# First gather indices of each pass loaded in the block before it, into a second index ring

**Profiler page.** How to read it: one execution, slowest core, us unless ns; L and a number is a source line. 1 busy time by engine, 2 the same in 40 slices (tenths; PEclk the granted TensorE clock), 3 DMA queues, 4 the chain that set the end, 5 groups by cost and what they waited for, 6 DMA issues and landing times. The chain is left out here.

```text
span 10497.1 us, 139928 instructions
## 1 busy us (share of the span) xinstructions
PE 6940.5 (66%) x27547; PEld 5115.6 (49%) x27548; DVE 5879.7 (56%) x15415; ACT 1849.5 (18%) x4288; POOL 7695.0 (73%) x8100
## 2 busy tenths in 40 slices
PE   6777777756555666666666665666666656666665
PEld 4666666644334444345555554444444434444443
DVE  6777777774565444467777776333333334444444
ACT  2333333333333333311111111000000000000000
POOL 4777777757777777777777775777777767777776
PEclk8888888865555555577777776555555555555555
DMA  6555555543333333333333332222222222222222
GB/s 199 142 142 142 143 142 142 142 121 85 107 103 95 93 92 92 87 84 92 92 92 92 92 92 70 62 63 62 63 63 63 62 58 67 65 66 65 67 65 65
DMA packets 843592, 979.82 MB, mean 93 GB/s; under 512 B 364800, under 2 KB 607155, under 8 KB 843205
## 3 DMA queue, kind: packets, MB, share of 16 engines
q0 software_dynamic: 284416, 637.53, 22.8%
q1 hardware_dynamic: 490673, 300.57, 10.5%
q10 hardware_dynamic: 68116, 38.21, 1.2%
HBM read 886.29 MB, written 63.62 MB: 90 GB/s over the span
## 5 line engine op out<-in xcount | busy, mean ns | idle before, releaser
L444 POOL DMA_INDIRECT c_rows<-rows,idx x3152 | 2977.2, 945 | 1045.3 <-issue 901.3
L1462 PE MATMUL bank<-c_onehot,c_rows 128*128 128x128 f32 x6304 | 2473.5, 497 | 1398.4 <-DMA c_rows<-rows,idx 1237.9
L1422 DVE TENSOR_TENSOR acc<-acc,bank 128x128 f32 x4816 | 1390.0, 289 | 3329.9 <-PE bank L1462 2817.6
L1462 PEld LDWEIGHTS bank<-c_onehot,c_rows 128*128 128x128 f32 x6304 | 1578.4, 312 | 2301.0 <-DMA c_rows<-rows,idx 1775.0
L444 POOL DMA_INDIRECT kv<-kv_rows,idx x1664 | 1572.7, 945 | 630.2 <-issue 494.6
L444 POOL DMA_INDIRECT w_rows<-rows,idx x1664 | 1611.0, 968 | 517.0 <-issue 505.1
L444 POOL DMA_INDIRECT m_rows<-rows,idx x1576 | 1496.8, 950 | 508.5 <-issue 467.2
L1462 PE MATMUL bank<-w_onehot,w_scaled 128*128 128x128 f32 x3328 | 1266.3, 494 | 846.5 <-ACT w_scaled L1438 782.0
L1462 PEld LDWEIGHTS bank<-w_onehot,w_scaled 128*128 128x128 f32 x3328 | 824.6, 310 | 1290.6 <-ACT w_scaled L1438 1122.7
L1438 ACT ACTIVATE w_scaled<-w_rows,w_weight 128x128 f32<-128x128 f32 x1664 | 663.0, 401 | 1420.1 <-DMA w_rows<-rows,idx 1094.6
L1563 PE MATMUL bank<-ident,m_rows 128*128 128x128 f32 x1576 | 433.0, 328 | 595.1 <-DMA m_rows<-rows,idx 587.0
(11 more groups left out here) (275 smaller groups left out, 6882.5 us busy)
## 6 DMA issues: line engine op xcount, KB each, us to landing
rel_wide<-rel_flat SPq DMA_DIRECT2D x208, 256.0 KB
w_a<-in_attr SPq DMA_DIRECT2D x208, 256.0 KB
m_resets<-short_start_pos SPq DMA_DIRECT2D x197, 256.0 KB
c_rows<-rows,idx POOLq DMA_INDIRECT x3152, 2.5
kv<-kv_rows,idx POOLq DMA_INDIRECT x1664, 2.8
w_rows<-rows,idx POOLq DMA_INDIRECT x1664, 2.5
m_rows<-rows,idx POOLq DMA_INDIRECT x1576, 2.5
q_win<-q_rows SPq DMA_DIRECT2D x208, 64.0 KB
```

Source lines behind the costliest of these rows:

```text
L444: pool.indirect_dma_start(ring[:, slot, :], None, table, bass.IndirectOffsetOnAxis(ap=mem.idx[:, slot:slot + 1], axis=0)).then_inc(gathers ...
L1422: nc.vector.tensor_tensor(window, window, mem.bank[bank][:, k % 4 * P:(k % 4 + 1) * P], ALU.add).then_inc(added, 1)
L1462: nc.tensor.matmul(mem.bank[bank][:, k % 4 * P:(k % 4 + 1) * P], source, onehot[:, m % 2, k, :], start=True, stop=True).then_inc(sums_read ...
```

**Timings so far.**

| what | value |
| --- | --- |
| time, median of 3 runs | 10502.97 us (10502.62 to 10503.15) |
| the profiled execution's own time | 10498.87 us |
| span of the profiled execution | 10497.1 us |
| busy: PE, DVE, ACT, POOL | 6940.5, 5879.7, 1849.5, 7695.0 us |
| GpSimd's share of the chain that ended last in the whole span | 13%, and 5% "issue" |

**Reference program.**

```python
x = _layernorm(x + attention(x, src, dst, ...))           # q[dst] . k[src], softmax over dst, sum of v[src]
x = _layernorm(x + segment_sum(x[src] * scale, dst))      # scale = edge_attr_8.sum * edge_attr_64.sum
x = _layernorm(x + relu(concat(x, segment_max(x[dst] - x[src], dst)) @ W + b))
x = _layernorm(x + conv(relu(conv(x, W1, b1)), W2, b2))   # conv: segment_sum((x @ W)[src] * norm, dst) + b
```

**Modification.** There are two index rings of the same size. A pass finds the indices of its first four batches in one of them: SyncE has loaded all 32 columns in one DMA as its last work in the block of the pass before (for the first pass, in the preparation), and has waited for them there. GpSimd doesn't wait for indices in its first four steps, and the pass's own loads begin with batch 4. After the weighted pass the list is chosen by the flag `short_ok`, for whose value SyncE now waits. The passes use rings 0, 1, 0, 1, 0.

```diff
-        self.idx = self.sb("idx", [P, RING], I32)
+        self.idx = [self.sb(f"idx{i}", [P, RING], I32) for i in range(2)]
...
+def load_first_idx(nc, mem, sp, idx, loaded, full, short=None):
+    if short is None:
+        sp.dma_start(idx[:, :], full[:, 0:RING]).then_inc(loaded, 16)
+    else:
+        with sp.If(load_flag(nc, mem.short_ok, mybir.EngineType.SP, 0)):
+            sp.dma_start(idx[:, :], short[:, 0:RING]).then_inc(loaded, 16)
+        with sp.Else():
+            sp.dma_start(idx[:, :], full[:, 0:RING]).then_inc(loaded, 16)
+    sp.wait_ge(loaded, 16)
...
             pipeline(sp, CHUNKS, 2, 3, load_and_store)
+            load_first_idx(nc, mem, sp, mem.idx[0], idx_first, src_tiles)
             for i in range(3):
                 sp.wait_ge(rows_stored[i], 32 * (CHUNKS // 3))
...
     def gather(s, i, m, on):
-        pool.wait_ge(gathers.idx_loaded[m], 16 * (i + 1))
+        wait(pool, gathers.idx_loaded[m], 16 * i)
...
-                                    bass.IndirectOffsetOnAxis(ap=mem.idx[:, slot:slot + 1], axis=0)
+                                    bass.IndirectOffsetOnAxis(ap=gathers.idx[:, slot:slot + 1], axis=0)
...
 def load_idx(mem, sp, gathers, src_tiles, s, m, used, used_per_step):
+    if isinstance(s, int) and s < 4:
+        return
     wait(sp, used, used_per_step * (s - 3))
-    sp.dma_start(mem.idx[:, 8 * m:8 * m + 8], src_tiles[:, bass.ds(8 * s, 8)]).then_inc(gathers.idx_loaded[m], 16)
+    sp.dma_start(gathers.idx[:, 8 * m:8 * m + 8], src_tiles[:, bass.ds(8 * s, 8)]).then_inc(gathers.idx_loaded[m], 16)
...
             pipeline(sp, BATCHES, 3, 4, loads)
+            load_first_idx(nc, mem, sp, mem.idx[1], next_idx, src_tiles)
...
             passed(sp, mybir.EngineType.SP, 0, loads, pairs.sync, shorten.sync if weighted else None)
+            if next_lists is not None:
+                load_first_idx(nc, mem, sp, mem.idx[1 - ring], next_idx, *next_lists)
...
             run_pass(nc, sp, mybir.EngineType.SP, 0, loads, pairs.sync, pairs.last_step, flag, early, late)
+            load_first_idx(nc, mem, sp, mem.idx[1 - ring], next_idx, *next_lists)
```

More of the change, by code:

```diff
@@ L140, with __init__ @@
 class Gathers:
-    def __init__(self, sem):
+    def __init__(self, sem, idx):
+        self.idx = idx
         self.gathered = [sem(f"gathered{i}") for i in range(RING)]
@@ L185, in prepare_and_project @@
 def prepare_and_project(nc, mem, dst_tiles, next_tiles, dst_flat, prev_flat, next_flat, first_dst, batch_last,
-                        xT, W_in, b_in, Wq, bq, Wk, bk, Wv, bv):
+                        xT, W_in, b_in, Wq, bq, Wk, bk, Wv, bv, src_tiles):
     with ExitStack() as ctx:
@@ L226, in prepare_and_project @@
         qkv_ps_ready, qkv_ready = sem("qkv_ps_ready"), sem("qkv_ready")
+        idx_first = sem("idx_first")
         block = ctx.enter_context(nc.Block())
@@ L503, in attention @@
         q_steps, add_steps, product_steps = sem("q_steps"), sem("add_steps"), sem("product_steps")
-        gathers = Gathers(sem)
+        gathers, next_idx = Gathers(sem, mem.idx[0]), sem("next_idx")
         block = ctx.enter_context(nc.Block())
@@ L1126, in __init__ @@
             sem(n) for n in ("flipped_ps", "flipped_read", "changed", "marks_ready", "checked", "wrong_ps"))
+        self.flag_made = sem("flag_made")
         self.ps_flip = (mem.bank[5], mem.bank[7])
@@ L1178, in sync @@
             sp.wait_ge(self.idx_stored, 16)
+            sp.wait_ge(self.flag_made, 1)
     def prepare_vector(self, dve):
@@ L1311, in vector @@
             dve.wait_ge(self.changed, 62)
-            nc.vector.tensor_scalar(mem.short_ok[:, :], self.total[:, :], 0.0, None, ALU.is_equal)
+            nc.vector.tensor_scalar(mem.short_ok[:, :], self.total[:, :], 0.0, None, ALU.is_equal).then_inc(self.flag_made, 1)
     def tensor(self, u):
@@ L1335, in tensor, with sum_layer @@
             nc.tensor.matmul(self.ps_flip[0][:, 0:4], mem.ones[:, :], self.wrong[:, :], start=True, stop=True).then_inc(self.wrong_ps, 1)
-def sum_layer(nc, mem, name, table, flag, early, late, stage, attr64=None, attr8=None, rows_of_edges=None):
+def sum_layer(nc, mem, name, table, flag, early, late, stage, ring, next_lists=None, attr64=None, attr8=None, rows_of_edges=None):
     weighted = attr64 is not None
@@ L1359, in sum_layer @@
         pairs = PairStage(nc, mem, ctx, sem, added, **stage)
-        gathers = Gathers(sem)
+        gathers, next_idx = Gathers(sem, mem.idx[ring]), sem("next_idx")
         shorten = Shorten(nc, mem, ctx, sem, rows_of_edges) if weighted else None
@@ L1466, in _, with min_layer @@
             passed(pe, mybir.EngineType.PE, 0, sums, pairs.tensor, shorten.tensor if weighted else None, pairs_first=True)
-def min_layer(nc, mem, table, flag, early, late, stage):
+def min_layer(nc, mem, table, flag, early, late, stage, ring, next_lists):
     with ExitStack() as ctx:
@@ L1761, in build @@
             prepare_and_project(nc, mem, t["dst_tiles"], t["next_tiles"], t["dst_flat"], t["prev_flat"], t["next_flat"], t["first_dst"],
-                                t["batch_last"], t["xT"], t["W_in"], t["b_in"], t["Wq"], t["bq"], t["Wk"], t["bk"], t["Wv"], t["bv"])
+                                t["batch_last"], t["xT"], t["W_in"], t["b_in"], t["Wq"], t["bq"], t["Wk"], t["bk"], t["Wv"], t["bv"], t["src_tiles"])
             attention(nc, mem, t["src_tiles"])
@@ L1768, in build @@
                                      SHORT_START, SHORT_DONE, False)
-        sum_layer(nc, mem, "w_", rows[0], mem.regular, full, full, dict(kind="weighted", x_from=rows[0], x_to=rows[1]),
+        lists = (full.src_tiles, short.src_tiles)
+        sum_layer(nc, mem, "w_", rows[0], mem.regular, full, full, dict(kind="weighted", x_from=rows[0], x_to=rows[1]), 1, lists,
                   t["attr64"], t["attr8"], (t["src_tiles"], t["dst_flat"], t["next_flat"]))
@@ L1772, in build @@
                   dict(kind="max", x_from=rows[1], x_to=rows[2], y_to=rows[3],
-                       w=t["W_max"][0:D, :], w_low=t["W_max"][D:2 * D, :], bias=t["b_max"], w_next=t["W1"]))
-        sum_layer(nc, mem, "c1_", rows[3], mem.short_ok, short, full, dict(kind="first_conv", y_from=rows[3], y_to=rows[4], bias=t["b1"], w_next=t["W2"]))
+                       w=t["W_max"][0:D, :], w_low=t["W_max"][D:2 * D, :], bias=t["b_max"], w_next=t["W1"]), 0, lists)
+        sum_layer(nc, mem, "c1_", rows[3], mem.short_ok, short, full, dict(kind="first_conv", y_from=rows[3], y_to=rows[4], bias=t["b1"], w_next=t["W2"]), 1, lists)
         sum_layer(nc, mem, "c2_", rows[4], mem.short_ok, short, full,
-                  dict(kind="second_conv", x_from=rows[2], y_from=rows[4], x_to=out, bias=t["b2"]))
+                  dict(kind="second_conv", x_from=rows[2], y_from=rows[4], x_to=out, bias=t["b2"]), 0)
 def kernel(**inputs):
```

**Forecast.** GpSimd's gathers were taken to set the pace within a pass. Of 18.9 us lost at five pass starts 4.2 stay, added loads cost nothing, so 14.7 us are saved: 10488.5 us, 0.14% less, range 10484 to 10497.

**After the run.** The edit hardly moved the run time (-0.13%).

The changed kernel takes 10489.92 us in the median of 20 runs (10486.03 to 10494.18); the kernel before takes 10503.47 us beside it (10500.03 to 10506.24, 20 runs). The ratio is 0.9987, 95% interval 0.9981 to 0.9993: 13.6 us less, or 0.13%. The profiled execution took 10486.54 us, with a span of 10484.8 us against 10497.1.

The account below looks back on a forecast made before the run.

Parts of the forecast that it names:

- the gathers pace a pass: Within each pass: GpSimd's gathers set the pace, so the whole pass moves forward as much as its first gather does.
- The saving of 14.7 us: Starts of the five passes: 18.9 us lost before the first gathers, less 4.2 that stay, leaves 14.7 us.
- 18.9 lost before: Before the change, from SyncE's first DMA to first gather: 2.65, 2.46, 5.49, 4.43 and 3.88 us, 18.9 in all.
- The term that stays: GpSimd's own start of each pass: 0.3 us in the first two, 1.2 in the last three, 4.2 in all.
- the added loads cost nothing: Block ends: a load of some 2.5 us fits in 8 us at convolution 1's end; other blocks alike; cost nothing.
- The forecast other side: GpSimd's stream starts slower, or gathers' gaps grow 5 ns, 40 us back, about 10528 us; slower by over 0.2%: 0.03.

**Why the prediction was right.**

**The main cause is the wait for the first indices, at the start of each of five passes, and it is gone.** From the start of the block to the first gather the five passes took 19.46 us together before and take 5.72 after, 13.74 us less, against a measured 13.55 (10503.47 to 10489.92 us, ratio 0.9987, interval 0.9981 to 0.9993). With that wait put back alone, and the second ring and the early loads kept, the kernel took 10504.33 us, 1.0001 of the kernel before. The interval allows for 7 to 20 us, so it is chance that the two agree within 0.2 us, but not that they agree in size.

**That the gathers pace a pass, so that it moves as a whole: held.** From first to last gather the five passes came to 10106.5 us before and 10108.6 after, and to between 10107.7 and 10110.3 in four other variants, in no order that follows the start. With one more index load in series at each start of the kernel before, the starts grew by 8.7 us and the median by 7.0.

**The saving of 14.7 us, as 18.9 lost before less 4.2 that stay: right in size, 1 us too high.** The term that stays was mis-sized: 5.72 us and not 4.2. It had been put at 0.3 us for the first two passes and 1.2 for the others; it measured 0.89, 0.71, 1.38, 1.54 and 1.19. The 0.3 us is the gap between one gather and the next. The first gather of a pass comes later behind GpSimd's last wait: 0.91, 0.77, 0.78, 0.80 and 0.78 us in the five passes, the same before and after. The last three passes add GpSimd's reading of the flag, 0.31 us in the convolutions and 0.50 in the minimum pass. The 18.9 us were counted from SyncE's first DMA; by the first instruction of SyncE or VectorE it is 19.46, as VectorE starts 0.5 us earlier in the weighted pass. This second error made up for a third of the first.

**That the added loads cost nothing: held, in one block narrowly.** SyncE has no more work to issue when ScalarE still has its last results to make and store. In the weighted, the minimum and the first convolution's block the load is issued 4.6, 14.2 and 6.6 us before the last store (in convolution 1 at 8478.45 and 8485.06 us). In the preparation the load follows directly on the last store (120.46 after 119.93), and VectorE's first instruction of the next block moved from 3.87 to 3.96 us behind that store's issue. Doing every early load twice cost 1.9 us there, and nothing to be seen in the others; the whole took 10492.39 us. When the load was made to wait for the last stores in three of the blocks, the ends of these grew by 0.8, 2.5 and 2.3 us, and the kernel took 10498.35 us.

The Trainium skill, "DMA: Bandwidth & Descriptors", in its "Rules for kernel authors", says to issue a DMA early and wait on its semaphore late, so that its fixed cost is overlapped. By that rule the trace agrees: the first gather came 1.2 us after the start of convolution 2 instead of 3.9, and the cost came back where the load was put behind the stores. The same page, under "Anatomy of one DMA", gives a fixed cost of about 2.0 us for a DMA, most of it the receipt of the write, for the path by which GpSimd issues. At the start of convolution 2 SyncE's first index load took 2.26 us on the chain and a repeated one 1.63; these are loads by another engine than the figure is for, it lies between them, and the measured ones are used.

**The forecast other side, GpSimd slow to start or each gather's gap longer by 5 ns: did not happen.** The mean gather stayed at 945 ns in the convolutions. From first to last gather the five passes grew by 2.0 us, which over their 8056 gathers (the prediction counted 8044) is 0.25 ns each. The first gather followed the block's start by 0.7 to 1.5 us.

The spans of the two profiled executions differ by 12.3 us, and this difference is not evidence by itself. It holds a preparation that ended 2.26 us sooner, which isn't the change's doing: in the three other profiled variants whose preparation has the same work as in the kernel before or in the changed one, it ended at 126.7, 126.9 and 128.8 us, against 126.1 and 123.8. The starts of the passes are what repeats.

**What to carry to other kernels.**

At a barrier between stages, look at what the engine that paces the next stage waits for first. If it is a small load that depends on nothing in the stage before, load it there, behind the last work of an engine that finishes early; the gain here was one load's latency plus what was issued ahead of it, 1.8 to 4.1 us per pass. Put it ahead of that engine's wait for the last stores, not behind, and count what the pacing engine still has to do by itself: it sets what is left.

**What the runs showed that was not expected.**

- What an index load costs the first gather differs from pass to pass. With two loads in series at each start, the first took 1.8, 1.8, 2.0, 2.6 and 2.2 us and the second, issued as the first landed, 1.6 to 1.8 in all five; together the second loads were worth 8.7 us. In the attention and weighted passes the first was as quick as the second; in the last three it was slower. Why was not tried.
- The first two passes, which read no flag, still needed 0.89 and 0.71 us from the block's start to the first gather. In all five passes of all six profiles the first gather starts 0.77 to 0.91 us after GpSimd's last wait, against a gap of about 0.3 us between one gather and the next.
- The preparation, some 125 us long, ended anywhere between 123.8 and 128.8 us in five profiles with the same or nearly the same work in it, a spread of 4.9 us; from one run to another the whole kernel spread over 4 to 8 us. A gain of 13.6 us needs the parts of the trace, not one span.
- The weighted block's end took 4.65 us from ScalarE's last store, against 3.5 in the minimum's and in convolution 1's, and hid most of a load put behind that store (0.8 us more instead of 2.3 to 2.5). In the changed kernel's trace VectorE comes last to the barrier there: it signals at 4461.84 us, the other engines by 4459.72, and the next block starts at 4462.19. In the kernel before it is the same (4466.92 against 4464.77). Why VectorE is late is open.
